# Transposes of the softmax weights ahead of the second half of each projection

## The diff under test

In each round with a projection, the transposes of the round's own softmax weights (`weights_tr`) go from after the second half to before it. The transposes of the next tile's rows (`rows`) go from the middle of round 0 to its end, behind a wait for exp. ScalarE's and VectorE's copies of them (`x_high`, `x_low`) go from round 0 to round 1, and on VectorE ahead of round 1's row maxima.

```diff
--- before.py
+++ after.py
@@ -1418,6 +1418,8 @@
                 def body(t, par, pair, first, last):
                     for r in range(ROUNDS):
                         rr = ROUNDS * t + r
+                        if r == 1 and not last:
+                            x_low(t + 1)
                         dve.wait_ge(sem("x3_s"), rr + 1)
                         nc.vector.tensor_reduce(mx[:].rearrange("p (j g) -> p j g", j=J3), s_ps, AX.X, ALU.max).then_inc(
                             sem("x3_max"), 1)
@@ -1430,7 +1432,6 @@
                         if not (first and r == 0):
                             out_norm(rr - 1, (r - 1) % ROUNDS, par if r else 1 - par)
                         if r == 0 and not last:
-                            x_low(t + 1)
                             k_cols(t + 1)
                         elif r == 1 and not last:
                             q_cols(t + 1, 1 - par)
@@ -1496,16 +1497,15 @@
                         rr = ROUNDS * t + r
                         if not (first and r == 0):
                             weigh(rr - 1)
-                        if r == 0:
+                        if r == 1:
                             if not last:
                                 x_high(t + 1)
-                        elif r == 1:
                             if inside(t - 2):
                                 out_stats(t - 2)
                         elif r == 2:
                             if part is not None:
                                 weight_squares(part)
-                        elif inside(t + 2):
+                        elif r == ROUNDS - 1 and inside(t + 2):
                             act.wait_ge(sem("x3_v"), t + 1)
                             context_high(t + 2, par, 16 * (pair + 2))
                 body(0, 0, 0, True, False)
@@ -1582,9 +1582,11 @@
                                                   qT[strip, par, r, tok], kx[strip, r, :, tok], start=True, stop=True)
                     mm.then_inc(sem("x3_s"), 1)
 
-                def weights_tr(rr):
+                def weights_tr(rr, rr_of_tile=None, tile=None):
                     pe.wait_ge(sem("x3_sub"), rr + 1)
                     after(pe, sem("x3_p"), rr)
+                    if rr_of_tile == 1:
+                        pe.wait_ge(sem("x3_xTl"), tile + 2)
                     for n in range(2 * J3):
                         mm = nc.tensor.transpose(p_ps[:, n * P:(n + 1) * P], p32[:, n * P:(n + 1) * P], ident[:, :])
                     mm.then_inc(sem("x3_pt"), 1)
@@ -1632,9 +1634,9 @@
                                 else:
                                     weighted(rr - 1, ROUNDS - 1, t - 1, nxt)
                             if last:
-                                return
-                            if r == 0:
-                                rows(t + 1)
+                                weights_tr(rr)
+                            else:
+                                weights_tr(rr, r, t)
 
                         if r == 0 and not last:
                             pe.wait_ge(sem("x3_el"), t + 2)
@@ -1658,8 +1660,8 @@
                         else:
                             between()
                         if r == 0 and not last:
-                            pe.wait_ge(sem("x3_xTl"), t + 2)
-                        weights_tr(rr)
+                            pe.wait_ge(sem("x3_p"), rr + 1)
+                            rows(t + 1)
                 schedule(pe, body)
                 weighted(ROUNDS * TILES - 1, ROUNDS - 1, TILES - 1, 1)
                 pe.wait_ge(sem("x3_x"), TILES - 1)
```

## The program it belongs to

```python
def proj(x, W, bias):
    y = x @ W.T + bias
    y = y.reshape(b, s, H, dk, M)          # H = 16, dk = 8, M = 4
    return jnp.transpose(y, (0, 2, 1, 3, 4))
qh, kh, vh = proj(q, Wq, bq), proj(k, Wk, bk), proj(v, Wv, bv)
qh, kh, vh = (interfere(qh), interfere(kh), interfere(vh))
scores = jnp.einsum('bhqdm,bhkdm->bhqkm', qh, kh) / math.sqrt(dk)
weights = jax.nn.softmax(scores, axis=3)
out = jnp.einsum('bhqkm,bhkdm->bhqdm', weights, vh)
out = jnp.transpose(out, (0, 2, 1, 3, 4)).reshape(b, s, dm)
return out @ Wo.T + bo
```

## Where the time went without the edit

| | |
|---|---|
| Time, median of 3 runs | 1313.71 us (1311.1 to 1313.78) |
| Profiled execution | 1317.45 us, span 1315.7 us |
| Mean granted TensorE clock | 0.954 of full |
| Busy over the span: PE, DVE, ACT, POOL | 1152.4, 819.7, 515.1, 444.2 us |
| Busy from 700 to 800 us: PE, DVE, ACT, POOL | 91.17, 77.24, 26.87, 41.30 us |

### Its profile

How to read it: one execution, slowest core, us unless ns; L and a number is a source line. 1 busy time by engine, 2 the same in 40 slices (tenths; PEclk the granted TensorE clock), 3 DMA queues, 4 the chain that set the end, 5 groups by cost and what they waited for, 6 DMA issues and landing times. The chain is left out here.

```text
span 1315.7 us, 28032 instructions
## 1 busy us (share of the span) xinstructions
PE 1152.4 (88%) x10440; PEld 709.1 (54%) x10440; DVE 819.7 (62%) x1444; ACT 515.1 (39%) x1118; POOL 444.2 (34%) x945
## 2 busy tenths in 40 slices
PE   8498897888987789589988989989957999999997
PEld 2144555665654655367656665666634555555554
DVE  3787673666656567378877878778845363353534
ACT  3864456993557725412222333234343111111110
POOL 0378475324532237643432435334413000000000
PEclk9798998998999989799999989899998999999999
DMA  9500001361004200350000000000000000000000
GB/s 345 158 0 1 1 1 41 111 212 48 1 16 139 71 1 1 130 224 10 10 19 11 10 11 19 10 11 2 26 10 9 0 33 1 1 32 0 32 0 33
DMA packets 31717, 59.05 MB, mean 45 GB/s; under 512 B 4432, under 2 KB 7632, under 8 KB 31504
## 3 DMA queue, kind: packets, MB, share of 16 engines
q1 hardware_dynamic: 31600, 57.35, 13.3%
HBM read 53.14 MB, written 4.19 MB: 44 GB/s over the span
## 5 line engine op out<-in xcount | busy, mean ns | idle before, releaser
L136 POOL TENSOR_TENSOR held<-ln_const 1x1 f32<-1x1 f32 x304 | 62.5, 206 | 348.1 <-ACT scratch L151 331.4
L1087 PE MATMUL ps<-wide,xnT 128*128 128x512 f16 (+3 forms) x1152 | 165.4, 302 | 2.6 <-DVE xnT L604 2.6
L1491 ACT ACTIVATE pT<-ps 128x1024 f32<-128x1024 f32 x64 | 65.6, 1025 | 209.8 <-PE ps L1589 209.8
L1775 DVE SCALAR_TENSOR_TENSOR wx<-ps,usc,wx 128x512 f32<-128x512 f32 x56 | 42.1, 751 | 166.7 <-ACT wx L1830 166.7
L1830 ACT ACTIVATE wx<-ps,gsc 128x512 f32<-128x512 f32 x56 | 38.6, 689 | 251.0 <-PE ps L1858 251.0
L1857 PE MATMUL ps<-xT,wx 128*128 128x512 f16 x336 | 127.9, 381 | 1.5 <-DVE xT L1742 1.5
L1087 PEld LDWEIGHTS ps<-wide,xnT 128*128 128x128 f16 x1152 | 90.9, 100 | 68.9 <-DVE xnT L604 3.1
L1872 PE MATMUL ps<-down_r,hid_r 128*128 128x512 f32 x448 | 123.1, 416 | 5.3 <-DVE hid_r L1781 5.3
L1858 PE MATMUL ps<-xT,wx 128*128 128x512 f16 x336 | 127.3, 379 | 0.0
L1422 DVE TENSOR_REDUCE mx<-ps 128x16 f32<-128x1024 f32 x64 | 78.3, 1224 | 39.0 <-PE ps L1581 38.5
L1872 PEld LDWEIGHTS ps<-down_r,hid_r 128*128 128x128 f32 x448 | 83.7, 188 | 29.6 <-DVE hid_r L1781 6.3
(11 more groups left out here) (259 smaller groups left out, 2258.4 us busy)
## 6 DMA issues: line engine op xcount, KB each, us to landing
eT<-in_ctxT SPq DMA_DIRECT2D x48, 256.0 KB, 2.7
erow<-in_ctx SPq DMA_DIRECT2D x32, 256.0 KB, 2.7
x<-in_x SPq DMA_DIRECT2D x2, 2048.0 KB, 16.3
out<-x SPq DMA_DIRECT2D x16, 256.0 KB, 2.0
wide<-in_gate_t SPq DMA_DIRECT2D x1, 3584.0 KB, 13.3
wide<-in_up_t SPq DMA_DIRECT2D x1, 3584.0 KB, 21.5
wx<-in_ctx SPq DMA_DIRECT2D x3, 1024.0 KB, 10.0
wide<-in_w SPq DMA_DIRECT2D x1, 3072.0 KB, 13.2
```

The costliest lines, as they stand in the source:

```text
L1087: last = nc.tensor.matmul(dst, xs[:, part, k, :], w[ph][:, k, cols], start=k == 0 and part == 0 and w is w_hi, stop=closed and k == KD - 1 ...
```

## Timing with the edit

The kernel now needs 2.8% more time.

The changed kernel takes 1348.75 us in the median of 4 runs (1346.98 to 1350.26), against 1312.4 us before on the same chip; the ratio is 1.028, with an interval of 1.0255 to 1.0305.

A forecast was written before the change was run, and what follows sets the result against it. TensorE was taken to set the pace in the third attention stage; 0.4 + 0.95 + 0.3 + 1.0 - 0.3 = 2.35 us per tile, 35 us over 15 tiles less about 1, gave 1348 us, range 1331 to 1364.

The forecast's parts named there:

- TensorE sets the pace, and there is little to gain: Third attention stage: TensorE busy 91 of 100 us; a new order gains only its waits, 0.3 us (xT) and 0.5 (vz) per tile.
- The loss per tile, 2.35 us: Third attention stage, waits no longer covered by transposes: 0.4 + 0.95 + 0.3 + 1.0 - 0.3 us per tile.
- an old wait of 0.3: Round 0: TensorE's existing 0.3 us wait for the low part of xT, forecast to go away.
- The subtraction does not bind, as the stalls hide it: Before the weight transposes: the subtraction ends near when TensorE now reaches them, and the new stalls hide that wait.
- 15 tiles with the same loss, less 1 us at the tail: Whole stage: 2.35 us over 15 tiles gives 35 us, less about 1 us as exp overlaps the last half projection.
- the top of the range: Whole kernel: 1364 us, for stalls that also lower the granted clock.
- A small chance of a faster kernel: Whole kernel: about 1305 us if new stalls fall with the loop's instruction gaps and old waits vanish; faster by over 0.2%: 0.06.

## Review

### Why the prediction was right

**The main cause.** In the third attention stage all four projections of a tile go through one PSUM bank (bank 7), and VectorE has to empty it before the next one can start. The eight transposes of the weights, 1.04 us, were TensorE's work between the end of a projection and the next use of that bank. With the transposes ahead of the second half, only the scores (about 0.65 us) stand there, and the evictions of 0.7 to 1.8 us show. The output projection's wait for the eviction of v grew from 6.3 to 18.6 us in all, q's first half now waits 13.3 us for xT, the transposed rows of the next tile, which TensorE now produces only at the end of the round before, and a tile without a loop boundary takes 26.08 instead of 23.84 us. The whole kernel takes 1348.75 instead of 1312.4 us.

**TensorE sets the pace, and there is little to gain: right.** Before, TensorE was busy 369.2 of the stage's 405.4 us. Its waits for xT and for vz, the evicted v, which are the waits that this order bears on most, were 4.4 and 6.3 us in all.

**The loss per tile, 2.35 us: right to 0.1 us in the tiles where it was worked out.** The forecast put 0.4 us behind q, 0.95 behind v, 1.0 in round 1 for the row transposes, and 0.3 behind the output projection less an old wait of 0.3. Measured, from one start of the scores to the next, were 0.34, 0.83, 0.97 and 0.10 us, 2.24 together. Run apart, the early transposes in rounds 1 to 3 gave 1339.64 us, those of round 0 with the row transposes 1325.82 us, and those of round 2 alone 1333.46 us, where the kernel before took 1318.76 us on that chip.

**The subtraction does not bind, as the stalls hide it: right in time, but it is nearer than it was said to be.** In the changed kernel the transposes' matmuls waited 7.4 us for it in all, against 4.5 before, and only in the first and the last tile; in the tiles between, the stalls hid it, as forecast. With the products with v placed ahead of the first half, the waits for the bank nearly vanished, and the transposes waited 29.9 us for the subtraction; the kernel still took 1340.8 us. VectorE's evictions now stand ahead of the row maxima that the same transposes need, in a closed chain: end of the projection, eviction, maxima (1.22 us), subtraction (1.22 us), transposes, second half of the next projection. The prediction counted only what covers the waits for the bank and for xT. That was enough for the time, but not for a repair: filling TensorE with other work gave back 0.8 us per tile (25.28 instead of 26.08) of 2.24. Shortening the eviction of v from 1.78 to 0.42 us in that kernel, with three quarters of v left out, brought the transposes 1.0 us nearer to the scores, and the kernel took 1325.43 us (1315.1 before on that chip); a tile gained 1.06 us among the earlier ones and 0.16 us among the later ones, where VectorE's layer norm is held up beside GpSimd. In the kernel before, the same shortening gave 1311.6 us, no clear difference, since there the eviction runs beside the transposes.

**15 tiles with the same loss, less 1 us at the tail: about right in the sum, not tile by tile, and the last microseconds of agreement are luck.** 35 us less 1 were forecast. In the traces the 15 intervals between evictions of v grew by 31.4 us in all, and the tail behind the last one shrank from 30.8 to 29.5 us, as the products' waits for exp fell from 3.1 to 1.0 us in all, so the stage lost 30.1 us. The medians differ by 36 us, since 2.6 us of the span lie outside the stage and the profiled execution before was 5 us above its median; the forecast had neither. In the later tiles the kernel before already takes 24.46 us, as its k projection waits 0.58 us for the addition to x, which comes behind a slow layer norm on VectorE:

```profile
901.24 1.83 DVE L172 TENSOR_SCALAR wx<-x,mean_var,rstd 128x512 f32 x1
...
903.82 1.50 PE L1557 MATMUL ps<-e,wx 128*128 128x128 f16 x24 [0.58 <-DVE x L1406]
```

This layer norm ran beside a cast of GpSimd; in the earlier tiles it took 0.89 us, beside an addition of GpSimd. There the change adds 1.62 us, not 2.24. The first two intervals between evictions of v grew by more, 3.1 and 3.4 us.

**The clock: named for the top of the range, and not what moved the time.** The mean granted clock of the profiled executions went from 0.954 to 0.949, and the executions of one kernel differ by nearly as much (0.949 to 0.953 after). Behind each pause at the loop boundary TensorE ran for some us at granted 0.50, the lower of its two levels: 21.2 us over five passes before, 23.7 us after, worth 1.3 us at most. The Trainium skill, TensorE: Matmul & The Clock Gate, section "What's actually happening", describes a gate with the levels 1.2 and 2.4 GHz that activity opens. By that rule the pause begins first and the low level follows, and the trace agrees: k's first half took up to 2.74 us behind a pause, where elsewhere it takes 1.50. The new waits of 0.2 to 1.3 us within a round lowered nothing: the granted clock was 1.00 in both stretches (716 to 720 and 719 to 728 us) that hold a wait for qT and the largest one for vz. One longer stall was followed by a low clock, as the top of the range had it: in the first tile a wait for the subtraction grew from 1.31 to 2.75 us, and behind it the granted clock was 0.50 for about 3 us. With the early transposes in rounds 1 to 3 alone the same wait came, and the clock fell behind it too (a mean of 0.73 from 587 to 592 us), so this is part of the loss, some 1.5 us, half of the 3 us.

**A small chance of a faster kernel: nothing of it came.** It was to need the new stalls falling together with the instruction gap of the loop, and all old waits vanishing. The pauses stayed (16.6 us in all on the scores and k's products before, 14.9 us after), and only their place moved, from behind the scores into them.

### What to carry to other kernels

Before moving work ahead within one engine's order, list what another engine does in its shadow. Here the transposes looked like the consumer of a late value, but their larger use was to stand between a projection and the emptying of its bank. If the other engine needs the freed moment for something on the same loop as well, putting different work there moves the wait instead of removing it: take the loop's own length (eviction, maxima, subtraction, transposes) and compare it with the round. The Trainium skill, Perfetto Trace Analysis, section "Optimizing Tensor Performance", advises letting independent groups of matmuls take different PSUM banks, so that emptying one overlaps the matmuls of the next. That fits the waits for bank 7 in this trace, the one bank of all four projections; no run here used a second bank.

### What the runs showed of the hardware

- TensorE's loop boundary costs a pause on instruction issue once per two tiles: 2.30 to 2.84 us ahead of k's first half before the change, and 1.98 to 2.53 us within the scores after it. The Trainium skill, Runtime: NRT & Kernel Launch, section "Instruction fetch mechanics", says that a taken branch whose target is not at hand stalls until it has been fetched. The trace shows such a pause in every pass seen, at the start of the loop's body; that fetching is its cause no run here isolated.
- The stretch at half clock behind the pause is short or long, 2.8 to 3.4 us or 5.6 to 6.8 us, in one and the same kernel and for the same instructions.
- VectorE's layer norm of one tile (128x512 f32) took 0.55 us while GpSimd was idle (in the changed kernel, at 701.26 us), 0.89 us beside an addition of GpSimd and 1.83 us beside a cast. In both of the latter it ended 0.28 us after GpSimd's instruction (741.36 and 741.08 us; 903.07 and 902.79 us).
